# Last attention: one head's second scores paired with the other head's first scores

### What does this kernel compute?

```python
x = x + layernorm(L0_attn(layernorm(x)))
x = x + layernorm(L0_ffn(layernorm(x)))
x = x + layernorm(L1_attn(layernorm(x)))        # the stage of the change
x = x + layernorm(L1_ffn(layernorm(x)))         # x: (4, 512, 256), float32

def L1_attn(x):                                  # 16 heads of 16
    q = (layernorm(x, ln_q) @ Wq + bq).reshape(b, c, 16, 16).transpose(0, 2, 1, 3)
    kv = (layernorm(x, ln_kv) @ Wkv + bkv).reshape(b, c, 2, 16, 16)
    k, v = kv[:, :, 0].transpose(0, 2, 1, 3), kv[:, :, 1].transpose(0, 2, 1, 3)
    q, k = apply_rotary(q * scale, x), apply_rotary(k * scale, x)
    qn, kn = layernorm(q, ln_h), layernorm(k, ln_h)
    logits = einsum('bhqd,bhkd->bhqk', qn, kn) / sqrt(16)
    att = softmax(logits, axis=-1)
    a = einsum('bhqk,bhkd->bhqd', att, v)
    return a.transpose(0, 2, 1, 3).reshape(b, c, 256) @ Wo + bo
```

### What does the change do?

Each step of the last attention has four score matmuls on TensorE: first scores of two heads and second scores of two heads. Before, both first scores are issued together and both second scores together, and the latter wait for both exps of the step before. After the change a step starts with the second scores of the lower head (partitions 0 to 63) and the first scores of the upper head (64 to 127); the second scores of the upper head and the first scores of the lower head are issued after the values product and the turns. Each second score waits for the exp that last read its own bank, and each exp waits for its own score. The first scores take their bank pair ahead of the second turn of the queries in the order of uses. The turns of the keys move from steps 23, 25, 27 and 29 of a batch to 23, 25, 26 and 29. In the last batch, where the second scores and values came at the end of the step, the order is now that of the other batches.

```diff
--- before.py
+++ after.py
@@ -1916,23 +1916,27 @@
         t = i // apart
         return b * TB + t if b < BATCH and i % apart == 0 and 0 <= t < TB else None
 
+    def keys_at(s):
+        b, i = s // PER_BATCH + 1, s % PER_BATCH
+        return b * TB + KEYS_AT.index(i) if b < BATCH and i in KEYS_AT else None
+
     def group_at(s, after):
         return (s - after) // GROUP if (s - after) % GROUP == 0 and 0 <= (s - after) // GROUP < GROUPS_ALL else None
 
     def batch_at(s, after):
         return (s - after) // PER_BATCH if (s - after) % PER_BATCH == 0 and 0 <= (s - after) // PER_BATCH < BATCH else None
 
-    KEYS_AT, PROJ_AT, V_AT, O_AT, A_AT, OUT_AT = 23, 0, 16, 29, 55, 58
+    KEYS_AT, PROJ_AT, V_AT, O_AT, A_AT, OUT_AT = (23, 25, 26, 29), 0, 16, 29, 55, 58
     pairs, singles = [], []
     for s in range(FIRST_STEP, LAST_STEP):
+        if 0 <= s < NP:
+            pairs.append(("max", s))
         if turned_again(s) is not None:
             pairs.append(("again", turned_again(s)))
-        if 0 <= s < NP:
-            pairs.append(("max", s))
         if turned_first(s) is not None:
             pairs.append(("first", turned_first(s)))
-        if tile_at(s, KEYS_AT, 2) is not None:
-            pairs.append(("keys", tile_at(s, KEYS_AT, 2)))
+        if keys_at(s) is not None:
+            pairs.append(("keys", keys_at(s)))
         if tile_at(s, PROJ_AT, 3) is not None:
             singles.append(("qk", tile_at(s, PROJ_AT, 3)))
         if tile_at(s, V_AT, 1) is not None:
@@ -2039,33 +2043,31 @@
                             x = pe.transpose(to[:, j, t * P:(t + 1) * P], pair(stack_q[b % 2], t, 2 * local + j), c.ident[:, :])
                     x.then_inc(done, 1)
 
-                def scores(f):
+                def scores(f, half):
                     b, grp = f // PER_BATCH, f // GROUP
                     t, j = f % GROUP // 2, grp % 4 * 2 + f % 2
-                    if f % GROUP == 0:
-                        pe.wait_ge(s_qe, grp + 1)
-                    if f % PER_BATCH == 0:
-                        pe.wait_ge(s_ke, (b + 1) * TB)
-                    pair_free(("max", f))
-                    to = two_banks(("max", f))
-                    for half in range(2):
-                        rows = slice(64 * half, 64 * half + 64)
-                        x = pe.matmul(to[:, half, :], qt[rows, j, t * P:(t + 1) * P], kt[rows, b % 2, j, :],
-                                      start=True, stop=True)
-                    x.then_inc(s_s1, 1)
-
-                def scores_t(g):
+                    if half == 1:
+                        if f % GROUP == 0:
+                            pe.wait_ge(s_qe, grp + 1)
+                        if f % PER_BATCH == 0:
+                            pe.wait_ge(s_ke, (b + 1) * TB)
+                        pair_free(("max", f))
+                    rows = slice(64 * half, 64 * half + 64)
+                    x = pe.matmul(two_banks(("max", f))[:, half, :], qt[rows, j, t * P:(t + 1) * P], kt[rows, b % 2, j, :],
+                                  start=True, stop=True)
+                    if half == 0:
+                        x.then_inc(s_s1, 1)
+
+                def scores_t(g, half):
                     b, grp = g // PER_BATCH, g // GROUP
                     k, j = g % GROUP // 2, grp % 4 * 2 + g % 2
-                    if g % GROUP == 0:
+                    if g % GROUP == 0 and half == 0:
                         pe.wait_ge(s_q2, grp + 1)
                     if g >= 1:
-                        pe.wait_ge(s_ex, 2 * g)
-                    for half in range(2):
-                        rows = slice(64 * half, 64 * half + 64)
-                        x = pe.matmul(second[half][:, :], kt[rows, b % 2, j, k * P:(k + 1) * P], qt[rows, j, :],
-                                      start=True, stop=True)
-                    x.then_inc(s_s2, 1)
+                        pe.wait_ge(s_ex, 2 * g - 1 + half)
+                    rows = slice(64 * half, 64 * half + 64)
+                    pe.matmul(second[half][:, :], kt[rows, b % 2, j, k * P:(k + 1) * P], qt[rows, j, :],
+                              start=True, stop=True).then_inc(s_s2, 1)
 
                 def values(quad):
                     grp, k = quad // TB, quad % TB
@@ -2079,10 +2081,15 @@
                                       start=(k == 0), stop=(k == TB - 1))
                     x.then_inc(s_pv, 1)
 
-                def second_pass(g):
-                    m = g - LAG
-                    if 0 <= g < NP:
-                        scores_t(g)
+                def scores_of(s, half):
+
+                    if 0 <= s - SECOND < NP:
+                        scores_t(s - SECOND, half)
+                    if 0 <= s < NP:
+                        scores(s, 1 - half)
+
+                def values_of(s):
+                    m = s - SECOND - LAG
                     if 0 <= m < NP and m % 2 == 1:
                         values(m // 2)
 
@@ -2116,13 +2123,11 @@
                 pe.wait_ge(s_bias, 1)
                 pe.wait_ge(s_z, 1)
                 for s in range(FIRST_STEP, LAST_STEP):
-                    if s < NP - PER_BATCH:
-                        second_pass(s - SECOND)
+                    scores_of(s, 0)
+                    values_of(s)
                     if turned_again(s) is not None:
                         pe.wait_ge(s_nl, turned_again(s) + 1)
                         turn_q("again", turned_again(s), s_tr2)
-                    if 0 <= s < NP:
-                        scores(s)
                     if turned_first(s) is not None:
                         grp = turned_first(s)
                         if grp % 4 == 0:
@@ -2132,8 +2137,9 @@
                             if grp >= 8:
                                 pe.wait_ge(s_clear, grp // 4 - 1)
                         turn_q("first", grp, s_trq)
-                    if tile_at(s, KEYS_AT, 2) is not None:
-                        turn_keys(tile_at(s, KEYS_AT, 2))
+                    if keys_at(s) is not None:
+                        turn_keys(keys_at(s))
+                    scores_of(s, 1)
                     if tile_at(s, PROJ_AT, 3) is not None:
                         project("qk", tile_at(s, PROJ_AT, 3))
                     if tile_at(s, V_AT, 1) is not None:
@@ -2146,8 +2152,6 @@
                     for half in range(2):
                         if batch_at(s, OUT_AT + half) is not None:
                             out(batch_at(s, OUT_AT + half) * 2 + half)
-                    if s >= NP - PER_BATCH:
-                        second_pass(s - SECOND)
 
             @block.scalar
             def _(act):
@@ -2179,7 +2183,7 @@
                     b, t = n // TB, n % TB
                     act.wait_ge(s_trk, n + 1)
                     if b >= 2 and t == 0:
-                        act.wait_ge(s_s2, (b - 1) * PER_BATCH)
+                        act.wait_ge(s_s2, (b - 1) * PER_BATCH * 2)
                     src = two_banks(("keys", n)).rearrange("p i (a n) -> p (i a) n", n=P)
                     act.activation(kt[:, b % 2, :, t * P:(t + 1) * P], src, ACT.Copy).then_inc(s_ke, 1)
 
@@ -2187,7 +2191,7 @@
                     local = grp % 4
                     act.wait_ge(ready, grp + 1)
                     if kind == "first" and grp >= 4:
-                        act.wait_ge(s_s2, (grp - 3) * GROUP)
+                        act.wait_ge(s_s2, (grp - 3) * GROUP * 2)
                     act.activation(qt[:, 2 * local:2 * local + 2, :], two_banks((kind, grp)), ACT.Copy).then_inc(done, 1)
 
                 def max_high(grp):
@@ -2199,7 +2203,7 @@
 
                 def exps(g):
                     for n in (2 * g, 2 * g + 1):
-                        act.wait_ge(s_s2, g + 1)
+                        act.wait_ge(s_s2, n + 1)
                         if n // 4 >= QUADS and n % 4 == 0:
                             act.wait_ge(s_pv, n // 4 - QUADS + 1)
                         act.activation(pt[:, n // 4 % QUADS, n % 4, :], second[n % 2][:, :], ACT.Exp).then_inc(s_ex, 1)
@@ -2223,8 +2227,8 @@
                         exps(s - SECOND)
                     if turned_first(s) is not None:
                         copy_q("first", turned_first(s), s_trq, s_qe)
-                    if tile_at(s, KEYS_AT, 2) is not None:
-                        copy_keys(tile_at(s, KEYS_AT, 2))
+                    if keys_at(s) is not None:
+                        copy_keys(keys_at(s))
                     if tile_at(s, 6, 3) is not None and b == 0:
                         square(tile_at(s, 6, 3))
                     if i == 17 and b < BATCH:
```

### Where does the old version spend its time?

How to read it: one execution, slowest core, us unless ns; L and a number is a source line. 1 busy time by engine, 2 the same in 40 slices (tenths; PEclk the granted TensorE clock), 3 DMA queues, 4 the chain that set the end, 5 groups by cost and what they waited for, 6 DMA issues and landing times. The chain is left out here.

```text
span 2678.8 us, 41674 instructions
## 1 busy us (share of the span) xinstructions
PE 2320.3 (87%) x12420; PEld 1524.9 (57%) x12420; DVE 1607.4 (60%) x5264; ACT 1294.6 (48%) x3755; POOL 1267.7 (47%) x1301
## 2 busy tenths in 40 slices
PE   5999999996999999999999599983688887699992
PEld 5888888883455555555555556542333343566661
DVE  5767667666767766766775533326756763643334
ACT  3444444444655656656666334432265565343332
POOL 2444444441655555555555168871444310038883
PEclk8999999998999999999999599995789999699996
DMA  5000000011000000000000745552000000515555
GB/s 174 1 16 16 16 16 16 16 52 44 1 1 1 1 1 1 1 1 1 1 1 1 257 75 86 86 76 87 0 1 1 1 1 1 208 38 86 86 86 122
DMA packets 72818, 112.30 MB, mean 42 GB/s; under 512 B 11504, under 2 KB 59632, under 8 KB 72240
## 3 DMA queue, kind: packets, MB, share of 16 engines
q0 software_dynamic: 30336, 42.73, 10.1%
q1 hardware_dynamic: 42304, 67.38, 7.3%
HBM read 80.72 MB, written 36.32 MB: 44 GB/s over the span
## 5 line engine op out<-in xcount | busy, mean ns | idle before, releaser
L1220 POOL TENSOR_TENSOR b_sm<-b_sm,b_rden 128x128 f32<-128x128 f32 (+3 forms) x512 | 355.1, 720 | 355.3 <-DVE b_rden L1173 355.2
L1113 ACT ACTIVATE b_sm<-b_sm,b_mn 128x128 f32<-128x128 f32 (+3 forms) x512 | 284.9, 568 | 22.7 <-DVE b_mn L1165 21.5
L1104 ACT ACTIVATE b_pt<-b_t 128x128 f32<-128x128 f32 (+3 forms) x512 | 195.8, 439 | 143.1 <-PE b_t L1042 142.9
L1165 DVE CUSTOM_DVE_ANT_0 b_sm<-b_f,maskB 128x128 f32<-128x128 f32 (+3 forms) x512 | 233.6, 489 | 2.1 <-issue 1.0
L1032 PE MATMUL b_f<-b_k,b_q 64*128 64x128 f32 (+3 forms) x1024 | 209.5, 485 | 28.9 <-DVE b_prod L1154 14.5
L1154 DVE SCALAR_TENSOR_TENSOR b_prod<-b_f,b_sin 32x512 f32<-32x512 f32 x320 | 219.8, 687 | 4.3
L2320 DVE TENSOR_REDUCE c_nm<-c_first 128x2 f32<-128x1024 f32 x128 | 155.5, 1221 | 92.7 <-PE c_first L2053 92.6
L1590 POOL DMA_INDIRECT XN<-rows,m_slots x158 | 156.9, 993 | 94.1 <-issue 46.6
L536 POOL TENSOR_TENSOR a_q<-a_prod 128x512 f32<-128x512 f32 x64 | 81.7, 1276 | 239.1 <-DVE a_prod L424 238.4
L1042 PE MATMUL b_t<-ident,b_sm 128*128 128x128 f32 x1280 | 193.3, 281 | 1.1 <-ACT b_pt L1104 0.8
L1042 PEld LDWEIGHTS b_t<-ident,b_sm 128*128 128x128 f32 x1280 | 142.4, 141 | 87.5 <-issue 60.3
(11 more groups left out here) (327 smaller groups left out, 5216.3 us busy)
## 6 DMA issues: line engine op xcount, KB each, us to landing
WM<-in_m_w_dram SPq DMA_DIRECT2D x4, 3072.0 KB, 16.9
WM<-in_m_w_dram SPq DMA_DIRECT2D x4, 2432.0 KB, 14.3
acc<-in_zeros_dram SPq DMA_DIRECT2D x3, 2176.0 KB, 15.4
n_part<-acc SPq DMA_DIRECT2D x12, 512.0 KB, 7.5
a_wa<-in_a_wa_dram SPq DMA_DIRECT2D x8, 512.0 KB, 4.7
b_w<-in_b_w_dram SPq DMA_DIRECT2D x1, 3072.0 KB, 10.9
XN<-rows,m_slots POOLq DMA_INDIRECT x158, 2.8
X<-in_x_dram SPq DMA_DIRECT2D x4, 512.0 KB, 5.7
```

What stands on the lines that cost most here:

```text
L1104: act.activation(pt[:, M % 2, head, 0:t + 1, t * P:(t + 1) * P], back_bank(("t", S, head))[:, 0:keys(t)].rearrange("p (k n) -> p k n", n=P ...
L1113: act.activation(sm[:, s, 0:keys(t)], sm[:, s, 0:keys(t)], ACT.Exp, scale=-1.0, bias=mn[:, s:s + 1], accum_out=den[:, s:s + 1]).then_inc(s ...
L1165: dve.tensor_tensor_reduce(sm[:, s, 0:keys(t)], front_bank(("s", S, head))[:, 0:keys(t)], mask[:, SEQ - keys(t):SEQ], 1.0, -3 * NEG, ALU.a ...
L1220: pool.tensor_tensor(sm[:, s, 0:keys(t)], sm[:, s, 0:keys(t)], rden[:, s:s + 1].to_broadcast([P, keys(t)]), ALU.mult).then_inc(s_pn, 1)
```

### How long did it take before?

| | |
|---|---|
| median of 3 runs | 2674.11 us (2671.8 to 2676.49) |
| profiled execution, its own time | 2680.91 us |
| its span in the trace | 2678.8 us |
| mean granted TensorE clock | 0.933 |
| stretch 1938 to 2262 us (second scores of the last attention): TensorE busy | 263.85 us of 324.00 |
| the same stretch: VectorE busy | 198.28 us |
| the same stretch: ScalarE busy | 204.92 us |
| the same stretch: granted clock | 0.96 |

### What was predicted before the run?

No engine was taken as full; TensorE, the busiest in the last attention, idled for ScalarE's exps, 48.5 us bounding the gain. 18 - 4 - 6 = 8 us slower gave 2682 us, range 2662 to 2697.

### Faster or slower?

The kernel now needs 2.1% more time.

| | before | after |
|---|---|---|
| median | 2675.3 us (4 runs, 2671.8 to 2676.84) | 2729.73 us (4 runs, 2725.51 to 2734.12) |
| ratio to before | | 1.0207, 95% interval 1.019 to 1.0224 |
| span of the profiled execution | 2678.8 us | 2732.0 us |
| mean granted TensorE clock | 0.933 | 0.924 |

A forecast was written before the change was run, and what follows sets the result against it.

The forecast's parts named there:

- 18 us lost where late scores stand behind a turn: Last attention: 15 first and 12 key turns each cost about 1 us more, a third hidden by projections; 18 us lost.
- 4 us gained in steps without a turn: Last attention, two steps without a turn: 3.27 us instead of 3.37 us, some 40 such pairs, 4 us gained.
- 6 us gained at late exps and in the last steps: In 16 groups, exp late behind the maxima copy: split returns half of 1.1 us; 6 us or more with tail.
- a unit price for the first turns: At a first turn: 1.84 us from late half to next bank pair, about 1 us more per turn.
- The prediction's way to a faster kernel: Beside projections, PE queue hides new maximum waits; half of 48.5 us exp waits goes: 2655 us; faster, chance 0.27.

### Why the prediction named the right side and missed the size

Forecast were 2682 us, 8 us slower, from 2662 to 2697 us. Measured were 2729.73 us, 54.4 us slower (ratio 1.0207, 1.019 to 1.0224). The direction was right, the size was not. The sum was 18 us lost where late scores stand behind a turn, less 4 us gained in steps without a turn and 6 us gained at late exps and in the last steps. The step that failed is that the sum had no term for the new order of the last batch.

Some words for what follows. The *late halves* are the scores that the changed kernel issues behind the values product and the turns: the upper head's second score and the lower head's first score of each step. A *second turn* turns the queries again with their maxima, a *first turn* for the first time, a *key turn* the keys. The *middle batches* are the stretch from the second turn of the first group of 8 steps to that of the twelfth, the *last batch* is what follows it.

**The main cause, and the term that the sum did not have: the last batch's order.** In the kernel before, the last batch issued the second scores and the values at the end of a step; the change puts them at the head. With this reordering alone, no score split, the kernel took 2699.98 us against 2678.97 us (ratio 1.0085), 21 us more. With the old order given back to the changed kernel it took 2696.6 us, 33.1 us less than the changed kernel; against the shortest execution of the changed kernel, 2721.01 us, in which the middle batches had the clock of the kernel before (0.94), it was 24.4 us. The way is seen at the second turn. ScalarE copies the turned queries ahead of the step's exps, in both kernels. In the old order the second scores are issued behind the turn, and before the next are due the values, first scores and a turn take 2.77 us, in which ScalarE does the copy and two exps: no wait. In the new order the second scores lie ready ahead of the turn while ScalarE stands idle for it (2.61 us in the kernel with the reordering alone), and the next second scores wait in turn: TensorE stands 1.66 us with the scores unsplit and 1.17 us with them split. Four steps with both turns went from 8.03 to 10.87 us in the last batch, and a group of 8 steps from 15.07 to 18.51 us at full clock. The prediction read its durations in this very batch, took them for the price of every step before the change, and did not price the reordering that the diff shows. (In that order the first scores 1.43 us behind the second ones, on which it built the new step, are those of the next step.) The price stood in the trace of the kernel before: in its middle batches, where the second scores are at the head of the step already, ScalarE stands 2.61 us at a second turn and TensorE 1.66 us, and two steps over both turns take 6.30 us. With the order alone changed the four steps took 9.97 us in the last batch, at a clock of 0.96; so the larger part of the 2.84 us is the order's and the rest the late halves'.

**The second cause: the late halves behind the turns, a term near its size with too narrow a reason.** The prediction had a unit price for the first turns: it put 1.84 us from a late half to the next bank pair, and the trace has 1.85 us (2252.17 - 2250.32) with 1.12 us of them idle. It counted 27 first and key turns, took a third off as hidden by projections, and came to 18 us. Issuing the late halves ahead of the turns gave 24.6 us back on the changed kernel (15.9 us against its shortest execution) and 20.7 us (2696.6 - 2675.9) with the old last batch. So the term was between 2 us too large and 7 us too small. Two things were missing in its reason. The second turns were not counted, though the new order of uses gives the step behind them the bank pair of the step before: from the late half at 2247.02 us to the next first score at 2248.87 us it is 1.85 us there too. And the bank pair is not all: with both first scores issued together at the late place TensorE's wait for the maxima fell from 24.6 to 3.5 us, and the kernel still took 2719.66 us, only 10.1 us less. What came back with the late halves ahead of the turns was ScalarE's wait for second scores as well, in the middle batches from 66.2 to 37.5 us, beside VectorE's for first scores from 90.8 to 62.7 us, both at a clock of 0.94.

**The gains did not reach the end.** The prediction set 4 us for pairs of steps without a turn and 6 us for late exps and the last steps. A pair without a turn did get shorter, from 3.36 to 3.27 us from values to values, the 0.1 us that were forecast. A pair with the copy of the maxima, where an exp is late, went from 4.47 to 4.01 us in the middle batches where no projection stood beside it, about the half of 1.1 us that was forecast (16 times that half would be 8.8 us, of which the sum took 6); in the last batch the old order had no such delay, and there the pair grew from 3.36 to 4.01 us. With both causes taken away, the old order in the last batch and the late halves ahead of the turns in the others, and the split kept, the kernel took 2675.9 us against 2676.37 us (ratio 1.0003, 0.999 to 1.0017). Against the kernel before, TensorE's idle time in the middle batches was 12.5 us less (47.67 to 35.18 us), but its busy time 8.3 us more (199.07 to 207.34 us), and the steps ahead of them ended 3.9 us later (1934.59 - 1930.65), for a reason that was not sought. In the last steps of the changed kernel no gain was left either: at a clock of 0.50 they took 27.11 us instead of 20.32 us. The prediction's way to a faster kernel was that half of the 48.5 us of TensorE's waits for exps goes (by its own numbers 2650 us, it wrote 2655 us). Those waits did fall to 28.6 us, and the time did not follow.

**The clock had no term.** In the last batch the granted clock went from 1.00 to 0.83, and from 1.00 to 0.50 behind the last turn. This follows the order and not the split: with the order alone changed it was 0.57 there, with the old order back in the changed kernel it was 1.00 and those steps took 17.56 us. In the groups before it fell, TensorE had been busy 13.97 of 18.51 us at full clock, where before it had been busy 12.84 of 15.07 us. The Trainium skill, in "TensorE: Matmul & The Clock Gate", section "What's actually happening", says that the throttled state is the default and that activity releases it; by that rule the waits of the new order take clock with them. The trace agrees in so far as behind the last turn the clock fell with the new order and not with the old one. It isn't shown which wait tips it: just at the fall, from 2276 to 2279 us, TensorE was busy 1.64 of 3.00 us, but in the kernel before it was so too from 2237 to 2240 us, and the clock stayed at 1.00.

**What stays open.** In the changed kernel's middle batches the clock fell in one profiled execution (0.88, 273.85 us) and not in the other (0.94, 261.45 us); the four runs with the old last batch lay within 1.3 us of each other, at 2696.16 to 2697.46 us. Whether a later part of the program can have anything to do with that was not tried, and so the share of the last batch's order is known only as 21 to 33 us, that of the late halves as 16 to 25 us. The two together are the whole loss, since without both of them nothing of it was left. That ScalarE's own order is what makes the new order dear is read from the traces; a kernel in which ScalarE does the exps ahead of the copy was not run.

### What carries over to other kernels?

Where a diff reorders one special range of a loop, such as the last batch, price it as a term of its own, and say of every row used from which range it comes: a duration read where the order is better is not the price of the rest. When an operation is split in two halves, look at what lies between them; the half that releases another engine should stand ahead of long work on the same queue, since in this kernel moving the late halves ahead of the turns, of 1.09 us each, gave back 24.6 us of the 54.4. Ask also in which order the reading engine takes its work: a product issued earlier gains nothing where its reader first does something that waits for the turn behind it. An idle time that a change takes away (here TensorE's for the exps, from 48.5 to 28.6 us) is worth nothing by itself; look for the one that replaces it (here 24.6 us for the maxima), and for busy time that grows.

### What did the runs show of the hardware?

The granted clock is not fixed by the instructions of a stretch: the same middle steps of the changed kernel had it at 1.00 in one execution and 0.66 in another, where 8 steps took 23.34 and 30.16 us:

```profile
2029.59:2059.75 30.16, 25.46 (x96) 10.72 (x97) 17.78 (x25) 13.91 (x22) 6.25 (x7) 0.66 0.00 1
```

```profile
2033.28:2056.62 23.34, 17.46 (x97) 7.97 (x97) 17.68 (x25) 13.91 (x22) 6.24 (x7) 1.00 0.00 1
```

A second score on partitions 0 to 63 and a first score on 64 to 127, for two different products and banks, run side by side: both start at 2241.30 us and last 0.50 us, as long as one of them. The Trainium skill states this in "TensorEngine Tiling (Array Packing)", section "Key Properties": different tiles can load weights and multiply in parallel. The trace agrees for the two multiplications.
